# Expert tiles on one core: the transposes of the next tile moved between the gate/up and down products, 71 tiles in place of 72

### What is the reference?

```python
logits = jnp.einsum('bsh,eh->bse', x, router_w)
probs = jax.nn.softmax(logits, axis=-1)
weights, indices = jax.lax.top_k(probs, K)            # K = 2 of E = 8
weights = weights / (weights.sum(axis=-1, keepdims=True) + 1e-06)
h13 = jnp.einsum('bsh,ehi->bsei', x, w13)             # 256 -> 2 * 512
gate, up = jnp.split(h13, 2, axis=-1)
h = jax.nn.silu(gate) * up
y = jnp.einsum('bsei,eih->bseh', h, w2)               # 512 -> 256
y_sel = jnp.take_along_axis(y, indices[..., None], axis=2)
return (y_sel * weights[..., None]).sum(axis=2)
```

### Which lines change?

The number of planned tiles NJ goes from 72 to 71. The order in a step of PE becomes: gate/up of tile j, transposes of the rows of tile j+1, down of tile j-1, transposes of the inner rows of tile j. ACT follows with tanh of tile j, the copy of the rows of tile j+1 and the load of tile j+3, `y` of tile j-1, the copy of the inner rows of tile j. DVE computes the row gate of tile j+1 at the end of tile j, behind `to` of tile j, where it had been at the start of its own tile.

```diff
-NJ = (2 * B * S) // P + E
+NJ = (2 * B * S) // P + E - 1
...
@@ -1359,59 +1359,79 @@
 
             scatter(0, 0)
             scatter(1, 1)
-            with pool.Fori(0, (NJ - 2) // 2) as i:
+            with pool.Fori(0, (NJ - 3) // 2) as i:
                 scatter(2 * i + 2, 0)
                 scatter(2 * i + 3, 1)
+            scatter(NJ - 1, 0)
 
         @block.tensor
         def _(pe):
             ident = table("ident")
 
-            def step(j, q, tile_here=True, tile_before=True):
-                m, r = j - 1, 1 - q
-                if tile_here:
-
-                    landed(pe, h_in, j, q)
+            def rows_T(j, q):
+
+                landed(pe, h_in, j, q)
+                if not isinstance(j, int) or j >= 1:
+                    pe.wait_ge(hT_sb, j)
+                for k in range(KD):
+                    last = pe.transpose(psH[:, k * P:(k + 1) * P], hin[:, q, k * P:(k + 1) * P], ident)
+                last.then_inc(hT_ps, 1)
+
+            def gate_up(j, q):
+
+                e = pe.value_load(plan[0:1, 0, bass.ds(j, 1)], min_val=0, max_val=E - 1)
+                pe.wait_ge(weights_ready, e + 1)
+                pe.wait_ge(hT_sb, j + 1)
+                if not isinstance(j, int) or j >= 2:
+                    pe.wait_ge(inner_sb, j - 1)
+                for g in range(2):
                     for k in range(KD):
-                        last = pe.transpose(psH[:, k * P:(k + 1) * P], hin[:, q, k * P:(k + 1) * P], ident)
-                    last.then_inc(hT_ps, 1)
-                if tile_before:
-
-                    pe.wait_ge(inner_sb, m + 1)
-                    for c in range(NC):
-                        last = pe.transpose(psT[:, c * P:(c + 1) * P], inner[:, r, c * P:(c + 1) * P], ident)
-                    last.then_inc(innerT_ps, 1)
-                if tile_here:
-
-                    e = pe.value_load(plan[0:1, 0, bass.ds(j, 1)], min_val=0, max_val=E - 1)
-                    pe.wait_ge(weights_ready, e + 1)
-                    pe.wait_ge(hT_sb, j + 1)
-                    for g in range(2):
-                        for k in range(KD):
-                            last = pe.matmul(gu[:, q, g], hT[:, q, k],
-                                             w13[:, bass.ds(e, 1), k, g * FF:(g + 1) * FF].rearrange("p o n -> p (o n)"),
-                                             start=(k == 0), stop=(k == KD - 1))
-                        last.then_inc(gu_ps, 1)
-                if tile_before:
-
-                    e = pe.value_load(plan[0:1, 0, bass.ds(m, 1)], min_val=0, max_val=E - 1)
-                    pe.wait_ge(innerT_sb, m + 1)
-                    if not isinstance(m, int) or m >= 2:
-                        pe.wait_ge(e_y_sb, m - 1)
-                    for c in range(NC):
-                        last = pe.matmul(psY[:, r, 0:D], innerT[:, r, c],
-                                         w2[:, bass.ds(e, 1), c, :].rearrange("p o n -> p (o n)"), start=(c == 0), stop=(c == NC - 1))
-                    last.then_inc(e_y_ps, 1)
+                        last = pe.matmul(gu[:, q, g], hT[:, q, k],
+                                         w13[:, bass.ds(e, 1), k, g * FF:(g + 1) * FF].rearrange("p o n -> p (o n)"),
+                                         start=(k == 0), stop=(k == KD - 1))
+                    last.then_inc(gu_ps, 1)
+
+            def inner_T(j, q):
+
+                pe.wait_ge(inner_sb, j + 1)
+                if not isinstance(j, int) or j >= 1:
+                    pe.wait_ge(innerT_sb, j)
+                for c in range(NC):
+                    last = pe.transpose(psT[:, c * P:(c + 1) * P], inner[:, q, c * P:(c + 1) * P], ident)
+                last.then_inc(innerT_ps, 1)
+
+            def down(j, q):
+
+                e = pe.value_load(plan[0:1, 0, bass.ds(j, 1)], min_val=0, max_val=E - 1)
+                pe.wait_ge(innerT_sb, j + 1)
+                if not isinstance(j, int) or j >= 2:
+                    pe.wait_ge(e_y_sb, j - 1)
+                for c in range(NC):
+                    last = pe.matmul(psY[:, q, 0:D], innerT[:, q, c],
+                                     w2[:, bass.ds(e, 1), c, :].rearrange("p o n -> p (o n)"), start=(c == 0), stop=(c == NC - 1))
+                last.then_inc(e_y_ps, 1)
+
+            def step(j, q):
+                gate_up(j, q)
+                rows_T(j + 1, 1 - q)
+                down(j - 1, 1 - q)
+                inner_T(j, q)
 
             pe.wait_ge(plan_step, N_TILES)
-            step(0, 0, tile_before=False)
+            rows_T(0, 0)
+            gate_up(0, 0)
+            rows_T(1, 1)
+            inner_T(0, 0)
             step(1, 1)
             step(2, 0)
-            with pe.Fori(0, (NJ - 4) // 2) as i:
+            with pe.Fori(0, (NJ - 5) // 2) as i:
                 step(2 * i + 3, 1)
                 step(2 * i + 4, 0)
-            step(NJ - 1, 1)
-            step(NJ, 0, tile_here=False)
+            step(NJ - 2, 1)
+            gate_up(NJ - 1, 0)
+            down(NJ - 2, 1)
+            inner_T(NJ - 1, 0)
+            down(NJ - 1, 0)
 
         @block.scalar
         def _(act):
@@ -1420,40 +1440,63 @@
                 row = act.value_load(plan[0:1, 1, bass.ds(j, 1)], min_val=0, max_val=E * CAP)
                 act.dma_start(hin[:, q], hs_dram[bass.ds(row, P), :]).then_inc(h_in[q], 16)
 
-            def step(j, q, tile_here=True, tile_before=True, load_next=True):
-                m, r = j - 1, 1 - q
-                if tile_here:
-                    act.wait_ge(hT_ps, j + 1)
-                    act.activation(hT[:, q], psH[:, 0:D].rearrange("p (k c) -> p k c", k=KD), ACT.Copy).then_inc(hT_sb, 1)
-                    if load_next:
-
-                        act.wait_ge(gate_sb, j + 1)
-                        load(j + 2, q)
-                if tile_before:
-                    act.wait_ge(innerT_ps, m + 1)
-                    act.activation(innerT[:, r], psT[:, :].rearrange("p (k c) -> p k c", k=NC), ACT.Copy).then_inc(innerT_sb, 1)
-                if tile_here:
-                    act.wait_ge(gu_ps, 2 * j + 1)
-                    act.activation(th[:, q], gu[:, q, 0], ACT.Tanh, scale=0.5).then_inc(tanh, 1)
-                if tile_before:
-                    act.wait_ge(e_y_ps, m + 1)
-                    if not isinstance(m, int) or m >= 2:
-                        act.wait_ge(added, 16 * (m - 1))
-                    act.activation(y[:, r], psY[:, r, 0:D], ACT.Copy, scale=gate[:, bass.ds(m, 1)]).then_inc(e_y_sb, 1)
+            def rows_sb(j, q, load_next=True):
+
+                act.wait_ge(hT_ps, j + 1)
+                if not isinstance(j, int) or j >= 2:
+                    act.wait_ge(gu_ps, 2 * j - 2)
+                act.activation(hT[:, q], psH[:, 0:D].rearrange("p (k c) -> p k c", k=KD), ACT.Copy).then_inc(hT_sb, 1)
+                if load_next:
+                    act.wait_ge(gate_sb, j + 1)
+                    load(j + 2, q)
+
+            def tanh_of(j, q):
+
+                act.wait_ge(gu_ps, 2 * j + 1)
+                if not isinstance(j, int) or j >= 2:
+                    act.wait_ge(gated_done, j - 1)
+                act.activation(th[:, q], gu[:, q, 0], ACT.Tanh, scale=0.5).then_inc(tanh, 1)
+
+            def y_of(j, q):
+
+                act.wait_ge(e_y_ps, j + 1)
+                if not isinstance(j, int) or j >= 2:
+                    act.wait_ge(added, 16 * (j - 1))
+                act.activation(y[:, q], psY[:, q, 0:D], ACT.Copy, scale=gate[:, bass.ds(j, 1)]).then_inc(e_y_sb, 1)
+
+            def inner_sbuf(j, q):
+
+                act.wait_ge(innerT_ps, j + 1)
+                if not isinstance(j, int) or j >= 2:
+                    act.wait_ge(e_y_ps, j - 1)
+                act.activation(innerT[:, q], psT[:, :].rearrange("p (k c) -> p k c", k=NC), ACT.Copy).then_inc(innerT_sb, 1)
+
+            def step(j, q, load_next=True):
+                tanh_of(j, q)
+                rows_sb(j + 1, 1 - q, load_next)
+                y_of(j - 1, 1 - q)
+                inner_sbuf(j, q)
+
             act.wait_ge(plan_step, N_TILES)
             act.wait_ge(padded, 16 * (E + 1))
             load(0, 0)
             load(1, 1)
-            step(0, 0, tile_before=False)
+            rows_sb(0, 0)
+            tanh_of(0, 0)
+            rows_sb(1, 1)
+            inner_sbuf(0, 0)
             step(1, 1)
             step(2, 0)
-            with act.Fori(0, (NJ - 6) // 2) as i:
+            with act.Fori(0, (NJ - 7) // 2) as i:
                 step(2 * i + 3, 1)
                 step(2 * i + 4, 0)
-            step(NJ - 3, 1)
-            step(NJ - 2, 0, load_next=False)
-            step(NJ - 1, 1, load_next=False)
-            step(NJ, 0, tile_here=False, load_next=False)
+            step(NJ - 4, 1)
+            step(NJ - 3, 0, load_next=False)
+            step(NJ - 2, 1, load_next=False)
+            tanh_of(NJ - 1, 0)
+            y_of(NJ - 2, 1)
+            inner_sbuf(NJ - 1, 0)
+            y_of(NJ - 1, 0)
 
         @block.vector
```

(11 more changed lines are left out.)

### What does the profiler show before the change?

How to read it: one execution, slowest core, us unless ns; L and a number is a source line. 1 busy time by engine, 2 the same in 40 slices (tenths; PEclk the granted TensorE clock), 3 DMA queues, 4 the chain that set the end, 5 groups by cost and what they waited for, 6 DMA issues and landing times. The chain is left out here.

```text
span 2005.4 us, 32768 instructions
## 1 busy us (share of the span) xinstructions
PE 1707.3 (85%) x10296; PEld 1294.2 (65%) x10297; DVE 1050.8 (52%) x2922; ACT 784.0 (39%) x1874; POOL 596.6 (30%) x906
## 2 busy tenths in 40 slices
PE   3679989999999999999998999877608999999995
PEld 2567777787787777877877778656404555555553
DVE  2245677677676776766767767643132232232231
ACT  1323546446345364463554643512202222322321
POOL 2121342423424334234243242321121222222222
PEclk9767999999889899998899998976558999999998
DMA  4010110111101111111011011000045222222224
GB/s 129 18 16 13 24 36 14 31 24 32 31 12 40 26 21 31 23 32 31 12 38 35 13 31 28 12 16 13 4 164 164 40 40 42 40 40 42 40 40 105
DMA packets 187407, 77.27 MB, mean 39 GB/s; under 512 B 151024, under 2 KB 181952, under 8 KB 185568
## 3 DMA queue, kind: packets, MB, share of 16 engines
q1 hardware_dynamic: 163120, 47.91, 10.4%
q0 software_dynamic: 13872, 19.16, 5.6%
q10 hardware_dynamic: 10368, 9.59, 1.8%
HBM read 49.06 MB, written 31.75 MB: 40 GB/s over the span
## 5 line engine op out<-in xcount | busy, mean ns | idle before, releaser
L1391 PE MATMUL gu<-w,hT 128*128 x576 | 268.1, 608 | 31.8 <-ACT hT L1427 31.5
L1391 PEld LDWEIGHTS gu<-w,hT 128*128 128x128 f32 x576 | 104.3, 191 | 153.3 <-issue 153.3
L1518 DVE SCALAR_TENSOR_TENSOR gated<-th,gu 128x512 f32<-128x512 f32 x72 | 49.5, 687 | 281.7 <-ACT th L1437 281.7
L392 POOL TENSOR_TENSOR s_C<-s_C,small_C 128x616 f32<-128x616 f32 x64 | 78.2, 1222 | 336.8 <-DVE small_C L1056 336.8
L218 POOL TENSOR_TENSOR small_C<-tab 128x1 f32<-128x1 f32 x80 | 16.2, 203 | 459.6 <-DVE small_C L975 330.1
L756 PEld LDWEIGHTS ps<-vmain_C,pT_C 128*128 128x128 f32 x1024 | 133.7, 201 | 23.5 <-ACT pT_C L530 16.1
L756 PE MATMUL ps<-vmain_C,pT_C 128*128 128x34 f32 x1024 | 135.9, 279 | 11.0 <-ACT pT_C L530 11.0
L522 ACT ACTIVATE s_C<-s_C 128x512 f32<-128x512 f32 x128 | 81.6, 637 | 147.8 <-POOL s_C L392 92.9
L1402 PEld LDWEIGHTS psY<-w,innerT 128*128 128x128 f32 x576 | 109.4, 190 | 46.1 <-issue 35.0
L1402 PE MATMUL psY<-w,innerT 128*128 x576 | 136.2, 379 | 0.8 <-ACT innerT L1434 0.8
L1357 POOL DMA_INDIRECT sum_scratch<-y,to x72 | 112.1, 1558 | 34.4 <-issue 34.4
(11 more groups left out here) (254 smaller groups left out, 3952.6 us busy)
## 6 DMA issues: line engine op xcount, KB each, us to landing
hin<-sorted_rows ACTq DMA_DIRECT2D x72, 130.0 KB, 2.1
w<-in_w SPq DMA_DIRECT2D x8, 1024.0 KB, 7.0
vw_A<-v_scratch SPq DMA_DIRECT2D x256, 22.0 KB, 2.1
w<-in_proj SPq DMA_DIRECT2D x4, 1024.0 KB, 8.7
x_A<-in_x SPq DMA_DIRECT2D x16, 256.0 KB, 2.7
v_scratch<-v_A SPq DMA_DIRECT2D x16, 256.0 KB, 2.1
sum_scratch<-x_out_C SPq DMA_DIRECT2D x16, 256.0 KB, 2.4
w<-in_w SPq DMA_DIRECT2D x8, 512.0 KB, 8.4
```

The source lines that it names most:

```text
L392: pool.tensor_tensor(t["s"][:, u % 2], t["s"][:, u % 2], mx.unsqueeze(2).broadcast_to([P, HH, SC]), ALU.subtract).then_inc(s["shift_p"], 1)
L1391: last = pe.matmul(gu[:, q, g], hT[:, q, k], w13[:, bass.ds(e, 1), k, g * FF:(g + 1) * FF].rearrange("p o n -> p (o n)"), start=(k == 0), ...
```

### How long did it take before?

| what | value |
|---|---|
| time, median of 3 runs | 2003.89 us (2003.3 to 2005.11) |
| the profiled execution: its own time / its span | 2007.28 us / 2005.4 us |
| PE busy, whole span | 1707.3 us (85%) |
| DVE / ACT / POOL busy, whole span | 1050.8 (52%) / 784.0 (39%) / 596.6 us (30%) |
| first gate/up product of the experts starts at | 1510.36 us |
| last `y` of the experts starts at | 1982.88 us |
| granted TensorE clock, 1560 to 1960 us | 1.00 |
| load of `hin`, 130 KB, 72 times | 2.1 us from issue to landing |

### Did it help?

Change in run time: +2.8%.

The changed kernel takes 2058.06 us (median of 4 runs, 2055.26 to 2067.44) against 2003.72 us of the kernel before (median of 4): the ratio is 1.0278, with an interval from 1.0244 to 1.0312. It is slower by 54 us, nearly four times the 14 us that the range allowed for.

A forecast was written before the change was run, and what follows sets the result against it. A new once-a-tile cycle of waits, about 6.7 us, was to bound the kernel in place of TensorE. From 2003.9 us, less 6.5 (tile left out) and 1.5 (start), plus 12 (cycle), it forecast 2008 us, range 1988 to 2018.

The forecast's parts named there:

- TensorE bounded the kernel before: Expert stage before the change: TensorE busy 6.08 us of the 6.53 us a tile, idle about 0.45 us awaiting transpose copies.
- the new order alone: TensorE's step: copies hidden behind the products, giving back some 32 us over 71 tiles if nothing else were in the way.
- a cycle of waits that goes round once a tile: Tile loop: add, landing, `to`, gate, load, `y`, next add; the same links spanned two tiles before; 12 us lost.
- the forecast sum: Whole kernel: 2003.9 - 6.5 - 1.5 + 12 = 2008 us, so slower; chance of slower 0.5.
- The length of the cycle: Tile loop: four links adding to 6.68 us, say 6.7 with semaphores; 0.17 us a tile over the 6.53 before.
- add to landing: Link of the cycle from the indirect add's issue to its landing, put at 3.8 us.
- `to` to the end of the gate: Link of the cycle on VectorE, from the start of `to` to the row gate's end, put at 0.62 us.
- gate to `y`: Link of the cycle on ScalarE, the load's issue, put at 0.83 us from the idle time before innerT.
- `y` to the next add: Link of the cycle from the start of `y` on ScalarE to the start of the add, put at 1.43 us.
- The tile left out: Planned tiles, one fewer: a gain of 6.5 us.
- slack at the start: Start of the tile loop, where the slack is used up first: a gain of 1 to 2 us.
- The other side: Tile loop: cycle shorter or not closed, TensorE sets 6.1 us a tile, ending at 1966 us; chance of faster 0.27.

### Why was the prediction wrong in size?

The main cause of the measured outcome, 2058.06 us against 2003.72 us: the change puts a cycle through three engines (VectorE, ScalarE, GpSimd) and a DMA into the tile loop, and its length of 7.42 us a tile replaces TensorE's 6.53. It goes: indirect add of tile j-2 lands; VectorE writes `to` of tile j, then the row gate of tile j+1, which the change had put behind it; ScalarE, in order, issues the next load behind that gate and only then computes `y` of tile j-1; GpSimd issues the add of tile j-1. With the row gate ahead of `to`, and nothing else undone, the kernel took 1961.61 us at 5.95 us a tile; with the load behind `y` and the copy of the inner rows instead, 1956.25 us, also at 5.95. With four idle copies put between `to` and the gate it took 2142.28 us, 1.18 us a tile more; with the same four copies outside the cycle 1957.77 us.

**TensorE bounded the kernel before, with some 0.45 us a tile of idle time: right.** With the cycle cut by putting the row gate ahead of `to`, TensorE is busy for 199.99 of 200 us and the period falls from 6.53 to 5.95 us, so 0.58 us a tile were to be had. The forecast that the new order alone would reach 6.08 us a tile was 0.13 too high, as it took out the idle time only. The main difference is that the two groups of transposes, which ran for 0.82 us together ahead of TensorE's wait in the kernel before (1757.85 to 1758.67), take 0.22 and 0.44 us between the products in the chain of that cut kernel. In the change as made this gain never showed, since the cycle set a longer period.

**The change closes a cycle of waits that goes round once a tile, longer than TensorE's work, and it makes the kernel slower: right.** It is shown by the kernel with the gate ahead of `to` and the one with the load at the end of ScalarE's step, which both lose the long period, and by the copies, which lengthen it only inside the cycle. The sign of the forecast sum rested in part on luck, though: its 4 us more were what was left of 12 us lost and 8 us won, far less than the 50 us that the error in the cycle's length came to, and that error happened to lie on the long side.

**The length of the cycle, put at 6.68 us and taken as 6.7: the step that failed.** It came to 7.42 us between 1600 and 1900 us. 0.72 us too few, 70 times, are 50 us, which is the miss from 2008 to 2058; that it fits to the microsecond is chance, as over the whole loop a period is 7.30 us in the mean (510.7 us in 70). Term by term, by the turn of 7.37 us from 1753.83 to 1761.20 in the changed kernel's trace:
- add to landing 3.8 us: right. From the add to `to` it is 3.81 us in this turn and 3.86 in the mean over the stretch.
- `to` to the end of the gate 0.62 us: it measured 0.78, in every tile of the stretch. In the kernel before a short and a long value take turns, and the forecast read the short one: 0.62 us in one tile (1750.50 to 1751.12, `mine` starts 0.06 us behind `to`) and 1.09 in the next (1756.95 to 1758.04).
- gate to `y`, with the issue of the load, 0.83 us: it measured 1.35, and this is the term that was mis-sized most, by 0.52 us. It was taken from the idle time between two ScalarE operations of the kernel before, the copy of the rows (`hT`) and that of the inner rows (`innerT`). There the gate had been ready for 0.9 us, and the read of the row number into a register began while the copy of the rows was still in work, at 1752.1 us in the tile that the forecast used. In the next tile it began earlier still, and the idle time was 0.52 us. Behind a gate that is itself the last to come, the whole of it is laid bare: from the gate's end 0.79 us to the issue of the load, of which two steps of the register read take 0.28 and 0.15, then 0.34 for the issue and 0.22 to `y`.
- `y` to the next add 1.43 us: right, 1.43.

The rows of the kernel before for the second and the third term, timeline first, then the view of line 1420, the register read, from 1750 to 1753.5 us:

```profile
1752.08 0.38 ACT L1427 ACTIVATE hT<-psH 128x256 f32<-128x256 f32 x1
...
1752.82 0.35 ACTq L1421 DMA_DIRECT2D hin<-sorted_rows  x1
...
1756.95 0.15 DVE L1527 TENSOR_SCALAR to<-token_of 128x1 int32 x1
...
1757.82 0.22 DVE L1511 SCALAR_TENSOR_TENSOR gate<-mine,hin 128x1 f32 x1
```

```profile
L1420 ACTq TENSOR_LOAD <-plan x1: 289/289/289, 1752.1 to 1752.1; - x1
```

**The tile left out gives 6.5 us: right within the noise.** With 71 tiles alone the kernel took 1998.18 us beside 2003.32, 5.1 us less, and the interval of the ratio spans 3.8 to 8.4 us. **The 1 to 2 us of slack at the start** were not measured by themselves.

**The other side, that the cycle doesn't bind and TensorE sets the period, 1966 us:** the kernel as changed never came near, but both kernels with the cycle cut came out a little below it, at 1961.61 and 1956.25 us. That the range ended at 2018 us was the same error as the sum: its upper end left 0.14 us a tile for the cycle's length to be off, while two of its four terms had been read in one tile each, where they overlap other work.

### What carries over to other kernels?

When an order is changed, follow for every wait what now stands behind it on its engine, and count how many tiles a closed loop of such waits spans: one that used to span two tiles and now spans one has half the time for the same links. Keep waits for a DMA's landing last in a step, behind all that another engine needs; here the row gate put ahead of that wait took the changed kernel from 2058 to 1962 us. The Trainium skill says the same of single transfers in "DMA: Bandwidth & Descriptors", section "Rules for kernel authors": issue the DMA early and wait on its semaphore late, so that its fixed cost overlaps with compute. The traces agree: 3.8 us from issue to landing cost nothing in the kernels with the cycle cut, and were half of each tile's time where `to` and the gate stood behind it. And when such a loop is added up, a link that overlaps other work in the trace can't be taken at the time it shows there: ScalarE's register read and load issue showed 0.83 us beside a copy and took 1.35 us behind the last signal to come. Look at several tiles too: the same link showed 0.83 and 0.52 us, and another 0.62 and 1.09 us, in turns.

### What did the runs show of the hardware?

- The register read ahead of a DMA's issue is a cost of its own when nothing hides it: 0.79 us from the end of the gate on VectorE to the start of the load's issue on ScalarE's queue, and 1.35 us to ScalarE's next operation. In the kernel before, where it began during a copy or ahead of it, 0.12 us (1758.99 to 1759.11) and 0.36 us (1752.46 to 1752.82) passed, in turns, between the end of the copy and the issue of the load.
- A VectorE copy of 128x512 f32 that shows 0.42 us in the profile put the end of the gate behind it back by 0.19 us, and four of them by 1.19 us; in a row each starts 0.33 to 0.34 us behind the one before. A row's duration is not what its removal or its addition is worth.
- The indirect add of 128 rows of 1 KB lands 3.7 to 3.8 us behind the start of its issue in the median of each kernel here, with TensorE busy for 152 or for 200 us of 200; 1.55 us of it is GpSimd's issue, so some 2.25 us follow. By the fit for transfers issued from GpSimd in the Trainium skill's "DMA: Bandwidth & Descriptors", section "Anatomy of one DMA — SWDGE (gpsimd) path", 2.0 us plus the bytes over 436 GB/s, an estimate for these 131,072 bytes would be 2.3 us. The trace agrees with it if it is counted from the end of the issue (2.25 us), and not from its start (3.8 us).
